# A decoder layer's attention: values six slots behind their scores

## The chip, the cores and the metric

The kernel runs on one core of a Trainium2 chip. The metric is the device time of one execution in microseconds. TensorE multiplies, VectorE (DVE), ScalarE (ACT) and GpSimd (POOL) work on elements, SyncE (SP) issues the DMAs.

## What is computed

One decoder layer over x (2 x 256 rows of 512): a selective scan, cross attention over 512 context rows and the 256 rows of x, and eight experts of which each row takes two, each step with a residual and a layer norm. The change touches the attention alone:

```python
q = rms_norm(latents @ Wq, q_norm_w)     # 32 heads of 128
k = rms_norm(kv @ Wk, k_norm_w)          # 8 key heads, kv = context and x
scores = einsum('bhgqd,bhkd->bhgqk', q, k) / sqrt(128)
out = einsum('bhgqk,bhkd->bhgqd', softmax(scores), v)
x = layernorm(x + out @ Wo)
```

## The kernel before

The products are made of fp16 pairs: each operand is split into a high and a low half, and three of the four products are summed. So one tile of scores is six matmuls (lines 1207 and 1210), one query or output-projection job twelve, one values job eighteen.

The attention goes over 8 groups (a key head with its 4 query heads), each of 16 slots (4 heads x 4 tiles of 128 rows). Group 0 is written out, groups 1 to 6 run in a loop of two turns with three groups each, group 7 is written out again. In slot s TensorE makes, in this order: the scores of slot s; a job that belongs to the slot, if any; and the values of the slot LAG = 5 before. The jobs of a group are: query products (`q_job`, line 1168) of heads 2 and 3 in slots 1 and 3 and of the next group's heads 0 and 1 in slots 9 and 13; the sums of squares that the query norm needs (`ss_job`, line 1178), in slots 2, 4, 11 and 15; and the output projection of the group before (`wo_job`, line 1192), one row tile each in slots 5 to 8. All jobs share one PSUM bank, PG. Slots 0, 10, 12 and 14 have no job, and those with a sum of squares only a short one; "light" is said of both.

What a slot's scores go through: VectorE takes the maximum (line 904) and makes the negative product for the exponent (line 911). ScalarE takes the exponential (654). VectorE makes the reciprocal of the sum (899). ScalarE writes the high half of the normed probabilities (638) in its next slot, and VectorE the low half (884) in the slot after that. SyncE then issues a transposing DMA (273) into one of four buffers `pt` (RING = 4), as soon as the low half is there and the values job that read the buffer last, of the job four before, is done (line 272). The values job waits for that DMA (1220). Scores use three PSUM rings, so those of slot n wait for the exponential of slot n - 3 (1202).

At the end of its slot s VectorE takes what TensorE's slot s + 1 leaves in PG: `wo_add` (894), `ss_evac` (878) or `q_low` (874). The last waits for ScalarE's `q_evac` (627 and 630), at the end of ScalarE's slot s. A `ss_job` waits for `q_low` and for the squares that `q_evac` writes. GpSimd makes the norm's factor from the sum (429) and splits the weights of the next group, four pieces of two instructions (373, 375) for the query weight in slots 4 to 7 (`A_AT`) and for the output weight in 10, 11, 13 and 14 (`B_AT`). `A_LD` and `B_LD` are the slots of SyncE's order in which the next weights are loaded behind a transposition. Every fourth slot ScalarE and VectorE take a finished head from the bank PO (`o_high` 644, `o_low` 889), and the next head's values wait for that.

After the last slot TensorE does the values that are still due between the last output projection's jobs, which then go to four banks.

Of the kernel before, what the change touches and what calls it, by code (L numbers as in the profile page):

```python
# [20 lines left out]
KVH, HD, GRP = 8, 128, 4  # L21
# [2 lines left out]
KT = KL // P  # L24
SLOTS = GRP * TT

LAG = 5
WO_AT = (5, 6, 7, 8)
Q_NEXT, Q_THIS = {9: 0, 13: 1}, {1: 2, 3: 3}
SS_NEXT, SS_THIS = {11: 0, 15: 1}, {2: 2, 4: 3}  # L30
A_AT, B_AT = (4, 5, 6, 7), (10, 11, 13, 14)
A_LD, B_LD = (8, 9, 10, 11), (0, 1, 2, 3)
RING = 4
NE = 8
RMS_EPS, LN_EPS = 1e-6, 1e-5
# [10 lines left out]
def decoder_layer(nc, xT, pieces, wx, wdt, dtb, alog, dskip, qnw, knw, wa, wb,  # L46
                  wg, bg, be, scratch, out):
    ctx = ExitStack()
    with ctx:
# [121 lines left out]
        def ring(n):  # L171

            bank = SR[:, n % 3 * 1024:n % 3 * 1024 + 1024]
            return bank[:, 0:KL], bank[:, 0:SC], bank[:, SC:KL]
# [293 lines left out]
        def _(act):  # L468
# [163 lines left out]
            def p_high(g, s, first=False):  # L632

                k, r = (s - 1) % SLOTS, (s - 1) % RING
                act.wait_ge(S["rl_done"], SLOTS * g + s)
                if not (first and s <= RING):
                    act.wait_ge(pt_ld[r], 16 * (4 * g + (s - 1) // RING))
                act.activation(phl[r][:, 0:KL], Pb[(s - 1) % RING], ACT.Copy, scale=rl[:, k:k + 1]).then_inc(S["p_hi"], 1)  # L638

            def o_high(n, s, free=None):  # L640
                act.wait_ge(S["pv_done"], n - LAG + 1)
                if free:
                    act.wait_ge(*free)
                act.activation(oT[0][:, (s // 4 - 2) % 4, :], PO[:, :], ACT.Copy).then_inc(S["o_hi"], 1)

            def slot(g, s, ph, first=False, final=False):
                n = SLOTS * g + s
                if s % 4 == 0 and not (first and s < 8):
                    o_high(n, s, (S["wo_mm"], 4 * g) if s == 8 and not first else None)
                act.wait_ge(S["negb_done"], n + 1)  # L650
                if not (first and s < RING):
                    act.wait_ge(S["p_lo"], n - RING + 1)
                h, t = s // 4, s % 4
                act.activation(Pb[s % RING], ring(ph + s)[0], ACT.Exp, scale=cq[:, h, t:t + 1],  # L654
                               bias=negb[:, s:s + 1], accum_out=lsum[:, s:s + 1]).then_inc(S["exp_done"], 1)
                if not (first and s == 0):
                    p_high(g, s, first)
                if s + 1 in Q_THIS and not (first and s + 1 == 1):
                    q_evac(g, Q_THIS[s + 1])
                if s + 1 in Q_NEXT and not final:  # L660
                    q_evac(g + 1, Q_NEXT[s + 1])
# [4 lines left out]
            for s in range(SLOTS):  # L666
                slot(0, s, 0, first=True)
# [4 lines left out]
            for s in range(SLOTS):  # L672
                slot(KVH - 1, s, 1, final=True)

            END = SLOTS * KVH
            p_high(KVH, 0)
            o_high(END, 0)
            for b in range(2):
                act.wait_ge(S["pv_done"], END - 2 + 2 * b)
                act.activation(oT[0][:, 3, b * SX:(b + 1) * SX], PO[:, b * SX:(b + 1) * SX], ACT.Copy)\  # L680
# [26 lines left out]
        def _(dve):  # L707
# [193 lines left out]
            def slot(g, s, ph, first=False, final=False):  # L901
                n = SLOTS * g + s
                dve.wait_ge(S["s_mm"], n + 1)
                dve.reduce_max(mx[:, s:s + 1], ring(ph + s)[0], AX.X).then_inc(S["mx_done"], 1)  # L904
                if not (first and s == 0):
                    recip(n, s)
                if s % 4 == 0:
                    dve.wait_ge(S["cq_done"], 4 * g + s // 4 + 1)
                dve.wait_ge(S["mx_done"], n + 1)

                dve.scalar_tensor_tensor(negb[:, s:s + 1], mx[:, s:s + 1], -1.0, cq[:, s // 4, s % 4:s % 4 + 1],  # L911
                                         ALU.mult, ALU.mult).then_inc(S["negb_done"], 1)
                if s % 4 == 0 and not (first and s < 8):
                    o_low(4 * g + s // 4 - 1, (s // 4 - 2) % 4)
                if not (first and s < 2):
                    p_low(n, s)
                if s + 1 in WO_AT and not first:
                    wo_add(g - 1, WO_AT.index(s + 1))
                if s + 1 in SS_THIS:
                    ss_evac(g, SS_THIS[s + 1])  # L920
                if s + 1 in SS_NEXT and not final:
                    ss_evac(g + 1, SS_NEXT[s + 1])
                if s + 1 in Q_THIS and not (first and s + 1 == 1):
                    q_low(g, Q_THIS[s + 1])
                if s + 1 in Q_NEXT and not final:
                    q_low(g + 1, Q_NEXT[s + 1])
# [14 lines left out]
            END = SLOTS * KVH  # L941
# [89 lines left out]
        def _(pe):  # L1031
# [182 lines left out]
            def values(g, s, first=False):  # L1214

                k4 = (s - LAG) % SLOTS
                past = (s - LAG) // SLOTS
                t, r = k4 % 4, k4 % RING
# [17 lines left out]
            def slot(g, s, ph, first=False, final=False):  # L1236
                n = SLOTS * g + s
                if first and s == 2:
                    pe.wait_ge(S["ss_read"], 2)
                scores(g, s, n, first, ph)  # L1240
                if s in SS_THIS:
                    ss_job(g, SS_THIS[s])
                if s in WO_AT and not first:
                    t = WO_AT.index(s)
                    if t == 0:
                        pe.wait_ge(S["ss_read"], 4 * g + 4)
                    else:
                        pe.wait_ge(S["wo_add"], 4 * g - 4 + t)
                    wo_job(g - 1, t)
                if s in Q_THIS and not (first and s == 1):  # L1250
                    pe.wait_ge(S["ss_read"], 4 * g + Q_THIS[s])
                    q_job(g, Q_THIS[s])
                if not final:
                    if s in Q_NEXT:
                        pe.wait_ge(S["ss_read"], 4 * g + 4 + Q_NEXT[s])
                        if Q_NEXT[s] == 0 and not first:
                            pe.wait_ge(S["wo_add"], 4 * g)
                        q_job(g + 1, Q_NEXT[s])
                    if s in SS_NEXT:
                        ss_job(g + 1, SS_NEXT[s])  # L1260
                if not (first and s < LAG):
                    values(g, s, first)
# [20 lines left out]

            END = SLOTS * KVH
            values(KVH, 0)
            pe.wait_ge(S["exp_done"], END - 1)
            for t in (0, 1):
                wo_job(KVH - 1, t, fbank[t], (0, 1))
            values(KVH, 1)
            values(KVH, 2)  # L1290
            pe.wait_ge(S["exp_done"], END)
            for t in (2, 3):
                wo_job(KVH - 1, t, fbank[t], (0, 1))
            for h in (2, 3):
                for t in (0, 1):
                    wo_job(KVH - 1, t, fbank[t], (h,))
            values(KVH, 3)
            values(KVH, 4)
            for t in (2, 3):
                wo_job(KVH - 1, t, fbank[t], (2,))  # L1300
            pe.wait_ge(S["o_lo"], 4 * KVH + 1)
# [94 lines left out]
```

## Time and profile before

| | us |
|---|---|
| median of 3 runs (lowest, highest) | 888.66 (888.41, 889.95) |
| the profiled execution | 887.96 |
| its span, first to last instruction | 886.2 |
| TensorE busy, share of the span | 754.5, 85% |
| VectorE busy | 616.4, 70% |
| ScalarE busy | 462.6, 52% |
| GpSimd busy | 406.1, 46% |

The attention's slots run from about 301 to 768 us. In the views below L1231 is line 1231 of the kernel; PEld is TensorE's weight load, which shows a stop more plainly than the matmuls, whose ends are modelled; RA and RB are the two arenas in which most tiles lie, PG, PO and SR the PSUM tensors. A transposition reads a buffer in RA or RB and writes one in RA. "[1.27 <-DMA RA<-RB]" means 1.27 us of idle time before the row, ended by the landing of such a DMA; "issue" means that the engine waited for nothing that the profile shows.

### The profile page before, as it was taken

How to read it: one execution, taken by the hardware profiler on the slowest of the kernel's cores; microseconds unless marked ns; L12 is line 12 of the kernel's file. 1: busy time of each engine (PE TensorE's matmuls, PEld its weight loads, DVE VectorE, ACT ScalarE, POOL GpSimd, SP SyncE). 2: the span in 40 equal slices, each digit the busy share in tenths (PEclk: the TensorE clock that was granted, in tenths of full speed). 3: DMA queues.
4: the chain of work that ended last, by engine and by line, in shares of the span. 5: the costliest groups of instructions: out<-in, count | busy, mean ns of one | idle time of the engine just before them, and what ended most of it. 6: DMA issues, size and time to landing. Idle time of an engine off the chain costs nothing.

```text
span 886.2 us, 15527 instructions
## 1 busy us (share of the span) xinstructions
PE 754.5 (85%) x5528; PEld 464.5 (52%) x5528; DVE 616.4 (70%) x950; ACT 462.6 (52%) x982; POOL 406.1 (46%) x347
## 2 busy tenths in 40 slices
PE   5057678877799989999989979999899999789995
PEld 2024344444444566666656656666566666544442
DVE  5867887889633487776767676677676777756666
ACT  4743365554334567566456565475565675622221
POOL 2955687777251145422432352254224326136881
PEclk7569798998999999999999999999999999999999
DMA  7600023000020469768667785697677777923211
GB/s 259 274 0 1 1 85 106 1 1 0 2 95 0 143 126 190 139 115 166 138 125 134 138 169 103 117 186 141 120 136 144 142 140 135 198 59 96 95 47 47
DMA packets 221106, 95.56 MB, mean 108 GB/s; under 512 B 204704, under 2 KB 204768, under 8 KB 220144
## 3 DMA queue, kind: packets, MB, share of 16 engines
q1 hardware_dynamic: 219088, 94.46, 49.2%
q8 instruction: 45, 0.74, 0.4%
q10 hardware_dynamic: 1952, 0.19, 0.2%
q14 instruction: 21, 0.17, 0.1%
HBM read 43.18 MB, written 1.11 MB: 50 GB/s over the span
## 4 chain that ended last, share of the span: by engine, by line
PE 59%; DVE 17%; DMA 9%; issue 7%; POOL 4%; ACT 3%; SPq 1%; DVEq 0%; POOLq 0%; ACTq 0%
PE PO L1231 9%; PE SR L1332 8%; PE PG L1192 8%; PE PG L1168 8%; DMA RA<-RB 6%; PE SR L1207 5%; PE PO L1051 5%; DVE SR L790 5%; PE PG L1051 4%; PE SR L1210 3%; PE SR L1051 3%; DVE mx L904 2%; DMA RA<-RA 2%; DVE RB L884 2%; PE PG L1178 2%
## 5 line engine op out<-in xcount | busy, mean ns | idle before, releaser
L654 ACT ACTIVATE RB<-SR,negb,cq 128x768 f32<-128x768 f32 x128 | 126.7, 990 | 127.2 <-DVE negb L911 125.6
L429 POOL TENSOR_TENSOR cq<-ssq,half 128x4 f32<-128x4 f32 x32 | 32.4, 1014 | 280.6 <-DVE ssq L878 280.6
L375 POOL TENSOR_TENSOR RB<-RB 128x512 f16<-128x512 f32 x96 | 127.1, 1324 | 8.0
L904 DVE TENSOR_REDUCE mx<-SR 128x1 f32<-128x768 f32 x128 | 121.5, 949 | 4.0 <-PE SR L1210 3.8
L1231 PE MATMUL PO<-RA,Vc_hi 128*128 128x128 f16 x1024 | 93.9, 221 | 24.9 <-DMA RA<-RB 20.2
L1231 PE MATMUL PO<-RA,RB 128*128 128x128 f16 x768 | 106.8, 221 | 0.0
L1207 PE MATMUL SR<-kTc_hi,RA 128*128 (+1 forms) x256 | 99.0, 387 | 4.0 <-issue 3.9
L1231 PEld LDWEIGHTS PO<-RA,Vc_hi 128*128 (+1 forms) x1024 | 72.6, 101 | 45.5 <-DMA RA<-RB 23.6
L373 POOL TENSOR_SCALAR RB<-RB 128x512 f16<-128x512 f32 x96 | 80.7, 841 | 22.1 <-PE SR L1332 14.0
L357 POOL TENSOR_TENSOR RB<-RB,Vc_lo 128x1024 f32<-128x1024 f32 x32 | 76.8, 2400 | 25.2 <-PE SR L1071 23.6
L1332 PE MATMUL SR<-RB 128*128 128x512 f16 x384 | 83.5, 379 | 2.8 <-DVE RB L817 1.7
L1051 PE MATMUL PO<-RA 128*128 128x512 f16 x192 | 57.9, 465 | 28.2 <-DVE RA L716 28.2
L1168 PE MATMUL PG<-RB 128*128 128x512 f16 x348 | 81.1, 384 | 0.0
L1192 PE MATMUL PG<-RB,RA 128*128 128x512 f16 x336 | 77.1, 379 | 0.0
L790 DVE TENSOR_TENSOR_SCAN SR<-SR,RB 128x1024 f32<-128x1024 f32 x32 | 73.2, 2288 | 3.3 <-POOL RB L357 3.3
L884 DVE SCALAR_TENSOR_TENSOR RB<-RB,rl 128x768 f16<-128x768 f32 x64 | 73.5, 1150 | 0.7 <-ACT RB L638 0.7
L874 DVE TENSOR_TENSOR RA<-PG,RA 128x512 f16<-128x512 f32 x29 | 20.1, 692 | 77.0 <-ACT RA L630 77.0
L884 DVE SCALAR_TENSOR_TENSOR RA<-RB,rl,RA 128x768 f16<-128x768 f32 x64 | 65.7, 1026 | 0.6 <-ACT RA L638 0.6
L1210 PE MATMUL SR<-RB,RA 128*128 (+1 forms) x384 | 64.3, 277 | 0.0
L1332 PEld LDWEIGHTS SR<-RB 128*128 128x128 f16 x384 | 37.4, 98 | 47.9 <-issue 3.5
L1231 PEld LDWEIGHTS PO<-RA,RB 128*128 (+1 forms) x768 | 59.8, 99 | 0.1
L638 ACT ACTIVATE RB<-RB,rl 128x768 f16<-128x768 f32 x64 | 59.1, 924 | 0.0
(171 smaller groups left out, 1399.1 us busy)
## 6 DMA issues: line engine op xcount, KB each, us to landing
RB<-wa SPq DMA_DIRECT2D x48, 256.0 KB, 4.3
RB<-wb SPq DMA_DIRECT2D x48, 256.0 KB, 3.9
RB<-scratch SPq DMA_DIRECT2D x16, 512.0 KB, 5.6
kTc_hi<-pieces SPq DMA_DIRECT2D x2, 1024.0 KB, 5.7
kTc_lo<-pieces SPq DMA_DIRECT2D x2, 1024.0 KB, 12.0
RA<-be SPq DMA_DIRECT2D x1, 2048.0 KB, 8.7
RB<-xT SPq DMA_DIRECT2D x4, 256.0 KB, 3.7
Vc_hi<-pieces SPq DMA_DIRECT2D x1, 1024.0 KB, 17.5
```

What stands on the lines that cost most here:

```text
L375: last = pool.tensor_tensor(w[1][:, c, :], f[:, c, :], w[0][:, c, :], ALU.subtract)
L654: act.activation(Pb[s % RING], ring(ph + s)[0], ACT.Exp, scale=cq[:, h, t:t + 1], bias=negb[:, s:s + 1], accum_out=lsum[:, s:s + 1]).then_ ...
L790: dve.tensor_tensor_scan(scn[c % 2], scn[c % 2], W[c], 0.0, ALU.mult, ALU.add).then_inc(S["h_ready"], 1)
L884: dve.scalar_tensor_tensor(phl[r][:, KL:2 * KL], Pb[r], rl[:, k:k + 1], phl[r][:, 0:KL], ALU.mult, ALU.subtract).then_inc(S["p_lo"], 1)
L904: dve.reduce_max(mx[:, s:s + 1], ring(ph + s)[0], AX.X).then_inc(S["mx_done"], 1)
L1051: last = pe.matmul(bank, src(a, c), pc[w][:, w0 + c, :], start=(m == 0), stop=(m == 11))
L1168: last = pe.matmul(bank[:, :], wA[w][:, c, h * HD:(h + 1) * HD], xh[a][:, c, :], start=(m == 0), stop=(m == 11))
L1192: last = pe.matmul(bank[:, :], oT[a][:, h, t * P:(t + 1) * P], wB[w][:, h, :], start=(h == 0 and (a, w) == PASS[0]), stop=(h == GRP - 1 an ...
L1207: pe.matmul(at_c, q[a][:, h, t * P:(t + 1) * P], kTc[w][:, g, b * SC:(b + 1) * SC], start=(m == 0), stop=(m == 2))
L1210: last = pe.matmul(at_x, q[a][:, h, t * P:(t + 1) * P], kTx[w][:, g, b * KX:(b + 1) * KX], start=(m == 0), stop=(m == 2))
L1231: last = pe.matmul(PO[:, t * P:(t + 1) * P], v, pt[r][:, a * KT + k, :], start=(m == 0), stop=(m == 3 * KT - 1))
L1332: last = pe.matmul(fbank[t], xh[a][:, c, t * P:(t + 1) * P], w[l][:, c, :], start=(m == 0), stop=(m == 11))
```

## The change

The values follow their scores by six slots instead of five, and each job stands one slot later, but for the sum of squares in slot 15. Heads are taken from PO in slots 1, 5, 9 and 13. `RING` stays 4. One more values job is left for the end of the attention. The number of instructions on each engine stays as it was.

```diff
--- before.py
+++ after.py
@@ -24,12 +24,12 @@
 KT = KL // P
 SLOTS = GRP * TT
 
-LAG = 5
-WO_AT = (5, 6, 7, 8)
-Q_NEXT, Q_THIS = {9: 0, 13: 1}, {1: 2, 3: 3}
-SS_NEXT, SS_THIS = {11: 0, 15: 1}, {2: 2, 4: 3}
-A_AT, B_AT = (4, 5, 6, 7), (10, 11, 13, 14)
-A_LD, B_LD = (8, 9, 10, 11), (0, 1, 2, 3)
+LAG = 6
+WO_AT = (6, 7, 8, 9)
+Q_NEXT, Q_THIS = {10: 0, 14: 1}, {2: 2, 4: 3}
+SS_NEXT, SS_THIS = {12: 0, 15: 1}, {3: 2, 5: 3}
+A_AT, B_AT = (5, 6, 7, 8), (11, 12, 14, 15)
+A_LD, B_LD = (9, 10, 11, 12), (0, 1, 2, 3)
 RING = 4
 NE = 8
 RMS_EPS, LN_EPS = 1e-6, 1e-5
@@ -645,8 +645,8 @@
 
             def slot(g, s, ph, first=False, final=False):
                 n = SLOTS * g + s
-                if s % 4 == 0 and not (first and s < 8):
-                    o_high(n, s, (S["wo_mm"], 4 * g) if s == 8 and not first else None)
+                if s % 4 == 1 and not (first and s < 9):
+                    o_high(n, s, (S["wo_mm"], 4 * g) if s == 9 and not first else None)
                 act.wait_ge(S["negb_done"], n + 1)
                 if not (first and s < RING):
                     act.wait_ge(S["p_lo"], n - RING + 1)
@@ -655,7 +655,7 @@
                                bias=negb[:, s:s + 1], accum_out=lsum[:, s:s + 1]).then_inc(S["exp_done"], 1)
                 if not (first and s == 0):
                     p_high(g, s, first)
-                if s + 1 in Q_THIS and not (first and s + 1 == 1):
+                if s + 1 in Q_THIS and not (first and s + 1 == 2):
                     q_evac(g, Q_THIS[s + 1])
                 if s + 1 in Q_NEXT and not final:
                     q_evac(g + 1, Q_NEXT[s + 1])
@@ -674,7 +674,7 @@
 
             END = SLOTS * KVH
             p_high(KVH, 0)
-            o_high(END, 0)
+            o_high(END + 1, 1)
             for b in range(2):
                 act.wait_ge(S["pv_done"], END - 2 + 2 * b)
                 act.activation(oT[0][:, 3, b * SX:(b + 1) * SX], PO[:, b * SX:(b + 1) * SX], ACT.Copy)\
@@ -910,7 +910,7 @@
 
                 dve.scalar_tensor_tensor(negb[:, s:s + 1], mx[:, s:s + 1], -1.0, cq[:, s // 4, s % 4:s % 4 + 1],
                                          ALU.mult, ALU.mult).then_inc(S["negb_done"], 1)
-                if s % 4 == 0 and not (first and s < 8):
+                if s % 4 == 1 and not (first and s < 9):
                     o_low(4 * g + s // 4 - 1, (s // 4 - 2) % 4)
                 if not (first and s < 2):
                     p_low(n, s)
@@ -920,7 +920,7 @@
                     ss_evac(g, SS_THIS[s + 1])
                 if s + 1 in SS_NEXT and not final:
                     ss_evac(g + 1, SS_NEXT[s + 1])
-                if s + 1 in Q_THIS and not (first and s + 1 == 1):
+                if s + 1 in Q_THIS and not (first and s + 1 == 2):
                     q_low(g, Q_THIS[s + 1])
                 if s + 1 in Q_NEXT and not final:
                     q_low(g + 1, Q_NEXT[s + 1])
@@ -1247,7 +1247,7 @@
                     else:
                         pe.wait_ge(S["wo_add"], 4 * g - 4 + t)
                     wo_job(g - 1, t)
-                if s in Q_THIS and not (first and s == 1):
+                if s in Q_THIS and not (first and s == 2):
                     pe.wait_ge(S["ss_read"], 4 * g + Q_THIS[s])
                     q_job(g, Q_THIS[s])
                 if not final:
@@ -1283,19 +1283,20 @@
 
             END = SLOTS * KVH
             values(KVH, 0)
+            values(KVH, 1)
             pe.wait_ge(S["exp_done"], END - 1)
             for t in (0, 1):
                 wo_job(KVH - 1, t, fbank[t], (0, 1))
-            values(KVH, 1)
             values(KVH, 2)
+            values(KVH, 3)
             pe.wait_ge(S["exp_done"], END)
             for t in (2, 3):
                 wo_job(KVH - 1, t, fbank[t], (0, 1))
             for h in (2, 3):
                 for t in (0, 1):
                     wo_job(KVH - 1, t, fbank[t], (h,))
-            values(KVH, 3)
             values(KVH, 4)
+            values(KVH, 5)
             for t in (2, 3):
                 wo_job(KVH - 1, t, fbank[t], (2,))
             pe.wait_ge(S["o_lo"], 4 * KVH + 1)
```

## Rows read from the trace of the kernel before

**Rows 1.** The page, part 1: busy us (share of the span) xinstructions.

```profile
PE 754.5 (85%) x5528; PEld 464.5 (52%) x5528; DVE 616.4 (70%) x950; ACT 462.6 (52%) x982; POOL 406.1 (46%) x347
```

**Rows 2.** Waits of TensorE's weight loads, 390 to 714: who waited for whom, total, times, longest.

```profile
PEld PO L1231 <- DMA RA<-RB: 17.8, 11, 2.9
PEld SR L1207 <- issue: 5.0, 5, 4.1
...
PEld PO L1231 <- DMA RA<-RA: 2.1, 2, 1.5
PEld SR L1210 <- issue: 1.7, 6, 0.3
PEld PG L1168 <- issue: 1.7, 6, 0.3
```

**Rows 3.** Chain of waits, group 3: start us, duration us, what.

```profile
505.47 2.60 PE PG L1168 x12
511.99 3.76 DMA RA<-RB
515.80 1.18 PE PO L1231 x18
517.95 2.60 PE PG L1168 x12
```

**Rows 4.** Timeline of weight loads, 505 to 518: start us, duration us, engine, line.

```profile
508.85 0.10 PEld L1207 LDWEIGHTS SR<-kTc_hi,RA 128*128 128x128 f16 x1
...
510.83 0.10 PEld L1207 LDWEIGHTS SR<-kTc_hi,RA 128*128 128x128 f16 x1
...
513.62 0.10 PEld L1207 LDWEIGHTS SR<-kTc_hi,RA 128*128 128x128 f16 x1
```

**Rows 5.** Waits of SyncE's own queue, 300 to 775.

```profile
SPq L273 <- DVE RB L884: 116.5, 58, 5.0
SPq L273 <- DVE RA L884: 109.4, 49, 14.1
```

**Rows 6.** Timeline of ScalarE, group 4, emptying the query bank; in brackets idle before, releaser.

```profile
571.61 0.60 ACT L627 ACTIVATE RA<-PG 128x512 f16<-128x512 f32 x1 [0.80 <-PE PG L1168]
...
584.11 0.60 ACT L627 ACTIVATE RA<-PG 128x512 f16<-128x512 f32 x1 [0.84 <-PE PG L1168]
...
596.59 0.60 ACT L627 ACTIVATE RA<-PG 128x512 f16<-128x512 f32 x1 [0.53 <-PE PG L1168]
```

**Rows 7.** Timeline of weight loads, group 2, slot 2.

```profile
413.81 0.97 PEld L1178 LDWEIGHTS PG<-ones,RA 128*128 128x128 f32 x8 [0.33 <-issue]
```

**Rows 8.** Timeline of VectorE, group 1, slots 9 and 12.

```profile
389.26 0.16 DVE L911 SCALAR_TENSOR_TENSOR negb<-mx,cq 128x1 f32<-128x1 f32 x1
...
395.45 0.76 DVE L911 SCALAR_TENSOR_TENSOR negb<-mx,cq 128x1 f32<-128x1 f32 x1
```

**Rows 9.** Timeline of GpSimd, group 1.

```profile
395.04 1.16 POOL L375 TENSOR_TENSOR RB<-RB 128x512 f16<-128x512 f32 x1
...
405.54 1.02 POOL L429 TENSOR_TENSOR cq<-ssq,half 128x4 f32<-128x4 f32 x1 [4.93 <-DVE ssq L878]
...
408.00 1.16 POOL L375 TENSOR_TENSOR RB<-RB 128x512 f16<-128x512 f32 x1
```

**Rows 10.** Waits of weight loads, 300 to 350 (group 0).

```profile
PEld PO L1231 <- DMA RA<-RA: 1.8, 1, 1.8
...
PEld PO L1231 <- DMA RA<-RB: 1.3, 1, 1.3
```

**Rows 11.** Waits of weight loads, 714 to 771 (group 7).

```profile
PEld PO L1231 <- DMA RA<-RB: 4.4, 4, 1.9
PEld PO L1231 <- issue: 1.9, 2, 1.1
```

**Rows 12.** Windows: stretch, its length, busy us by engine, granted clock, DMA share, GB/s.

```profile
398.00:411.00 13.00, 11.77 (x119) 8.41 (x118) 10.03 (x19) 8.86 (x16) 6.07 (x6) 1.00 1.02 201
```

**Rows 13.** Timeline of matmuls behind the attention loop.

```profile
783.58 1.47 PE L1192 MATMUL SR<-RB,RA 128*128 128x512 f16 x6 [1.53 <-DVE RA L950]
```

## The prediction

> **What bounds the kernel now.** The page's first part comes first: TensorE is busy 85% of the span [rows 1], no other engine comes near, so only what stops TensorE counts. The view of waits, cut to TensorE's weight loads and to 390 to 714 us (attention groups 1 to 6), shows what stops it there. Thirteen times it stands ahead of a values job (line 1231) until a transposing DMA lands, 17.8 + 2.1 = 19.9 us. The other large entry is one stop of 4.1 us by "issue" ahead of a scores job, where the loop goes back; and there are many pieces of 0.2 to 0.3 us called issue [rows 2]. Those at lines 1207, 1210 and 1168 are TensorE at the lower of its two clocks, 1.2 instead of 2.4 GHz, behind a stop of 2.9 us twice and behind the loop's return once.
>
> The chain of waits in group 3 then shows one such stop whole. The query job of slot 9 runs at 505.47 and ends at 508.07. The transposition of job 7 is issued at 511.99, 3.92 us behind it, takes 3.76 us, and its values start at 515.80. The next query job, of slot 13, comes 12.48 us after the first [rows 3]. The timeline gives TensorE's own pitch: 1.98 us for a slot with scores and values alone, 2.79 us with a sum of squares (0.81 us more) [rows 4], and 2.60 us more with a query job. Four slots with one sum and one query job are 4 x 1.98 + 0.81 + 2.60 = 11.33 us; the stop costs 12.48 - 11.33 = 1.15 us. It follows from the order on VectorE. VectorE's slot 8 ends with the low half of the query job of TensorE's slot 9; the low half of job 7's probabilities stands behind it, in VectorE's slot 9; the values are wanted in slot 12, with three light slots between.
>
> **The change part by part.**
> *Values one slot later, all jobs one slot later.* The query job is now in slot 10, and the job whose probabilities stand behind it is job 8, wanted in slot 14, behind that slot's own query job. The transposition lands 3.92 + 3.76 = 7.68 us after the query job's end; it is wanted 11.33 us after. The slack was about -1.1 us and becomes 3.65 us. Even the long waits (2.9 us [rows 2]) fit. The second run of light slots (query job in 14, next in 2, job 12 wanted in 18) is the same sum. So I take all thirteen waits as gone: 19.9 us less about 0.1 each, which such a job shows anyway (1.15 lost of a wait of 1.27), is 18.5 us. With the two stops of 2.9 us goes the lower clock behind them: 1.7 + 1.7 us for lines 1210 and 1168 in twelve pieces, two of them (0.6) the loop's, and 0.5 for line 1207: 3.3 us [rows 2]. The loop's own 4.1 us stays.
>
> *Four buffers of turned probabilities kept.* A transposition now waits for the values job that TensorE does in the same slot in which VectorE makes the low half. SyncE's waits before a transposition were all on VectorE and none on TensorE [rows 5]. With the change values end 1.2 us after the query job in such a slot, and the low half is done 3.9 us after it: 2.7 us to spare. In output-projection slots VectorE first adds the product and then has its own slot; by my estimate 2.9 us against 1.2. I take 0. Behind the waiting transposition stand the next one and the weight loads in SyncE's queue; a delay up to the 3.65 us of slack costs nothing, beyond it one for one.
>
> *The sum of squares in slot 15 stays.* It stood two slots behind its query job, now one. One slot behind, such a sum shows 0.33 us of idle [rows 7], since it waits until ScalarE and VectorE have emptied the bank. And ScalarE will be late there. From one emptying of the query bank to its readiness for the next it took 584.11 - 0.84 - 571.61 = 11.66 us [rows 6]; the idle 0.84 existed only because TensorE had stopped. Against 11.33 us it is 0.33 us late. The new wait at slot 15 is 0.33 + 0.33 = 0.66 us. Bounds: 0 and 2 us (the stop removed and the idle together).
>
> *The next light stretch.* ScalarE's readiness took 596.59 - 0.53 - 584.11 = 11.95 us there [rows 6]. In it VectorE's product for the exponent (line 911) is held until GpSimd's subtraction is over: 0.76 us instead of 0.16, ending at 396.21 as GpSimd's row ends at 396.20 [rows 8, 9]. In slots 15 to 1 GpSimd had one piece of the output weight [rows 9]; now it has two, at 14 and 15, and it starts a slot nearer to the query job. I add one more block of 0.6 us: 12.55. ScalarE is then ready 0.33 + 12.55 = 12.88 us after the query job's end, TensorE arrives after 11.33 + 0.66 = 11.99: the sum of slot 3 waits 0.9 us more. Bounds: 0.3 (no block) and 1.5 (two blocks). After it only two slots follow until the query job of slot 4, with TensorE slower than ScalarE; there nothing carries over.
> The row shows the block; the Trainium skill ("SBUF — State Buffer", on the shared port pair) says why: VectorE with two SBUF inputs and GpSimd hold it as an exclusive lock for a whole instruction. The trace agrees here. By that rule each further piece can hold VectorE again; without it the one block would be chance, and the time 3 us lower (5 x 0.6).
>
> These waits come in groups 1 to 6 for slot 15 (6 x 0.66 = 4.0 us) and in five groups for slot 3 (group 4 starts behind the loop's return, group 1 is in the next item): 5 x 0.9 = 4.5. Together 8.5 us come back.
>
> *Group 0.* It has waits of 1.8 and 1.3 us [rows 10], but no output projection, so ScalarE and VectorE pace it. Values start a slot later, the query job with them. Bounds 0 and 3.1; I take 1.2.
>
> *Group 7 and the end.* There no query jobs follow slot 9, and TensorE waits on VectorE's pace and transpositions (4.4 and 1.9 us [rows 11]). The last output projection comes one light slot later, +1.98 us; behind it VectorE has one slot fewer (some 2.0 us). The same transposition, of job 11, opens the block behind the loop. I take 0, bounds -2 and +2. What stands behind, the wait at 783.58 [rows 13], isn't touched. All moved weight loads keep their distance to the jobs (the B loads stay at slots 0 to 3; GpSimd wants them from slot 11): 0.
>
> Sum: 18.5 + 3.3 + 1.2 - 8.5 = 14.5 us. The profiled execution took 887.96 us (span 886.2, 1.8 around it): 873.5 us. The median of the runs is 0.7 higher, 888.66; so I say 874.2 us.
>
> **The rivals.**
> *Nothing is given back.* If ScalarE keeps pace and the second block falls on nothing, only 0.33 us at each slot 15 remains, 2 us: 21 us gained, 867.7. For: TensorE's light stretch is only 3% shorter than ScalarE's. Against: the idle of 0.84 and 0.53 us [rows 6] is less than the stop taken away.
> *The light stretches stay as long as they are.* ScalarE, VectorE or the DMA engines pace them: in 398 to 411 us the DMA share is 1.02 [rows 12], full. Then only what was longer than the usual wait goes: 19.9 - 13 x 1.27 = 3.4, and 3.3 of clock: 882. For: that full share. Against: it empties in the output-projection slots, and 3.65 us of slack covers it.
> *The wait moves to the buffer.* Transpositions held by the fourth buffer land as late as before: 888.7, no change. It needs TensorE's values more than 2.7 us behind VectorE's low half for a start, and 3.65 more; rows 5 speak against it.
> *Slower: ScalarE's lateness stays.* Its place is the three sums of squares one slot behind a query job (15, 3 and 5). If ScalarE doesn't catch up between slots 2 and 4, each waits; the point is at (18.5 + 3.3 + 1.2) / 6 = 3.8 us a group, 1.3 us a sum. At 1.6 us a sum it gives back 28.8, some 5.8 more than is gained: 894. For: two slots of slack turned into one. Against: TensorE needs 1.98 x 2 + 2.60 + 0.81 = 7.4 us there, ScalarE two slots of some 2.1 and the emptying.
>
> **How the numbers follow.** The forecast 0.50, with its own range 871 to 878 from the bounds of slots 15 and 3; nothing given back 0.15; stretches as long 0.22; buffer or no effect 0.07; slower 0.06. A measurement of this kernel tells about 0.2% (1.8 us) from no change. Faster 0.87, same 0.07, slower 0.06. The range for 8 in 10 takes in most of the two rivals at the sides: 868.5 to 882.
>
> **What would show it.** Waits of line 1231 on DMAs from 390 us on near 0; TensorE's clock full in groups 2 and 5; the distance of query jobs 10 and 14 about 11.3 us; line 1178 idle 0.7 us in slot 15 and 1.2 in slot 3, ended by ScalarE or VectorE; line 911 blocked twice behind slot 15. SyncE's transpositions waiting on line 1231 would show the buffer rival. It is wrong if values still wait for DMAs, or if line 1178 waits over 1.3 us in each of the three slots.

## The result, and the profile after

| | before | after |
|---|---|---|
| median (lowest, highest), us | 888.55 (888.41, 889.95), 4 runs | 869.16 (868.44, 870.91), 4 runs |
| ratio to before, 95% interval | | 0.9765 (0.9733 to 0.9797) |
| the profiled execution, us | 887.96 | 870.91 |
| its span, us | 886.2 | 869.1 |

The change makes the kernel faster: by 2.35% by the ratio of the table (2.0 to 2.7%), by 19.4 us (2.2%) by the medians, and by 17.05 us between the two profiled executions. The profiled one of after was the slowest of its four, 1.75 us above their median, and that of before was 0.6 us below its own; this is the whole of the difference between 19.4 and 17.05. The rest of this text compares traces, and goes by 17.05. Two executions of a kernel below took 1029 and 3142 us where its others took 884 to 896; the medians and ratios leave them out.

The page of the kernel after, parts 1, 4 and 5:

```profile
PE 750.3 (86%) x5528; PEld 464.4 (53%) x5528; DVE 625.2 (72%) x950; ACT 460.6 (53%) x982; POOL 403.3 (46%) x347
...
PE 51%; DVE 24%; issue 11%; ACT 6%; POOL 5%; DMA 1%; DVEq 0%; SPq 0%; ACTq 0%; POOLq 0%
...
L1231 PE MATMUL PO<-RA,Vc_hi 128*128 128x128 f16 x1024 | 93.2, 220 | 5.8 <-DVE RA L889 2.8
```

The same two lines of the page of before, part 4 and L1231:

```profile
PE 59%; DVE 17%; DMA 9%; issue 7%; POOL 4%; ACT 3%; SPq 1%; DVEq 0%; POOLq 0%; ACTq 0%
...
L1231 PE MATMUL PO<-RA,Vc_hi 128*128 128x128 f16 x1024 | 93.9, 221 | 24.9 <-DMA RA<-RB 20.2
```

Part 1 hardly moves [rows 1]. The idle time ahead of the values falls from 24.9 to 5.8 us. In the chain that ended last the DMAs drop from 9% to 1%, but TensorE's share falls too, 59% to 51%, and VectorE's rises from 17% to 24% and ScalarE's from 3% to 6%. So the wait for transpositions went away and something of VectorE and ScalarE took a part of its place.

Which part, the waits of the weight loads of after show, for 390 to 720 us (groups 1 to 6; whose wait, for whom, total, times, longest); they answer [rows 2]:

```profile
PEld PG L1178 <- issue: 8.2, 18, 0.7
PEld SR L1207 <- issue: 4.4, 3, 4.0
PEld SR L1210 <- issue: 0.6, 2, 0.3
```

No values job waits for a DMA. The pieces of line 1168 and four of the six of line 1210, TensorE at 1.2 GHz behind a stop, are gone as well: the stops of 2.9 us don't occur, and the granted clock is 1.00 in every group but the one with the loop's return. What grew are the waits of the sums of squares (L1178): 18 of them, 8.2 us. The view of before, 390 to 720 us, has nine:

```profile
PEld PG L1178 <- issue: 3.0, 9, 0.3
```

A tenth of 0.33 us, of slot 4 in group 7, lies behind that window at 727.15; its counterpart in after (711.20) is within. So 8.2 us stand against 3.3. The timeline of after has the three that follow group 1's query jobs, in slot 15 and in slots 3 and 5 behind it:

```profile
400.81 0.97 PEld L1178 LDWEIGHTS PG<-ones,RA 128*128 128x128 f32 x8 [0.40 <-issue]
...
412.82 0.97 PEld L1178 LDWEIGHTS PG<-ones,RA 128*128 128x128 f32 x8 [0.71 <-issue]
...
420.50 0.97 PEld L1178 LDWEIGHTS PG<-ones,RA 128*128 128x128 f32 x8 [0.33 <-issue]
```

The view calls these waits "issue". The chain of waits of after, 410 to 414 us, shows what they are, here for the one of 0.71 us: ScalarE (L630) and then VectorE (L874) empty the bank PG, and the sum follows at once.

```profile
411.42 0.50 ACT RA L630
...
412.01 0.70 DVE RA L874
...
412.85 1.02 PE PG L1178 x8
```

The query jobs of slot 10 (9 in before) give each group's length. From the chain of waits of after:

```profile
384.79 2.60 PE PG L1168 x12
...
441.83 2.60 PE PG L1168 x12
...
498.86 2.60 PE PG L1168 x12
...
561.52 2.60 PE PG L1168 x12
...
618.55 2.60 PE PG L1168 x12
...
675.58 2.60 PE PG L1168 x12
```

Four of the five distances are 57.03 or 57.04; the third, 62.66, has the loop's return in it. In before the same distances are 58.96, 62.65, 63.51, 58.62 and 61.76: no two alike, since in most light stretches the transposition came 1.2 to 1.7 us late and in two of them 2.9; the third distance has the loop's return here too. The change takes away the scatter with the wait.

### The profile page after: what moved, and what is told of

Read it like the earlier page. It is cut to its first block, busy times and chain, and to the rows that moved or that the text cites. A ratio compares the mean times of both kernels' runs of the same rounds, so it can differ in the third digit from the quotient of the medians.

```text
span 869.1 us, 15527 instructions
## 1 busy us (share of the span) xinstructions
PE 750.3 (86%) x5528; PEld 464.4 (53%) x5528; DVE 625.2 (72%) x950; ACT 460.6 (53%) x982; POOL 403.3 (46%) x347
## 3 DMA queue, kind: packets, MB, share of 16 engines
HBM read 43.18 MB, written 1.11 MB: 51 GB/s over the span
## 4 chain that ended last, share of the span: by engine, by line
PE 51%; DVE 24%; issue 11%; ACT 6%; POOL 5%; DMA 1%; DVEq 0%; SPq 0%; ACTq 0%; POOLq 0%
PE SR L1333 8%; PE PG L1192 8%; PE PO L1231 6%; DVE mx L904 6%; PE PO L1051 5%; DVE SR L790 5%; PE PG L1168 4%; PE SR L1207 4%; PE PG L1051 4%; PE SR L1051 3%; PE SR L1210 2%; DVE RA L884 2%; DVE RB L884 2%; PE PG L1178 2%; POOL RB L357 1%
## 5 line engine op out<-in xcount | busy, mean ns | idle before, releaser
L375 POOL TENSOR_TENSOR RB<-RB 128x512 f16<-128x512 f32 x96 | 128.9, 1343 | 8.0
L1231 PE MATMUL PO<-RA,RB 128*128 128x128 f16 x768 | 106.4, 220 | 0.0
L1231 PE MATMUL PO<-RA,Vc_hi 128*128 128x128 f16 x1024 | 93.2, 220 | 5.8 <-DVE RA L889 2.8
L373 POOL TENSOR_SCALAR RB<-RB 128x512 f16<-128x512 f32 x96 | 76.2, 793 | 22.1 <-PE SR L1333 14.0
L1231 PEld LDWEIGHTS PO<-RA,Vc_hi 128*128 (+1 forms) x1024 | 74.0, 101 | 21.3 <-issue 3.3
L884 DVE SCALAR_TENSOR_TENSOR RB<-RB,rl 128x768 f16<-128x768 f32 x64 | 81.9, 1281 | 0.7 <-ACT RB L638 0.7
L1168 PE MATMUL PG<-RB 128*128 128x512 f16 x348 | 79.8, 379 | 1.9 <-POOL RB L375 1.5
L884 DVE SCALAR_TENSOR_TENSOR RA<-RB,rl,RA 128x768 f16<-128x768 f32 x64 | 69.6, 1088 | 0.6 <-ACT RA L638 0.6
L1231 PEld LDWEIGHTS PO<-RA,RB 128*128 (+1 forms) x768 | 59.6, 98 | 0.1
L638 ACT ACTIVATE RA<-RB,rl 128x768 f16<-128x768 f32 x64 | 59.1, 924 | 0.0
```

The lines of the kernel that those rows point to most:

```text
L375: last = pool.tensor_tensor(w[1][:, c, :], f[:, c, :], w[0][:, c, :], ALU.subtract)
L884: dve.scalar_tensor_tensor(phl[r][:, KL:2 * KL], Pb[r], rl[:, k:k + 1], phl[r][:, 0:KL], ALU.mult, ALU.subtract).then_inc(S["p_lo"], 1)
L1168: last = pe.matmul(bank[:, :], wA[w][:, c, h * HD:(h + 1) * HD], xh[a][:, c, :], start=(m == 0), stop=(m == 11))
L1231: last = pe.matmul(PO[:, t * P:(t + 1) * P], v, pt[r][:, a * KT + k, :], start=(m == 0), stop=(m == 3 * KT - 1))
```

## Experiments

Each is one edit of the kernel after, unless it says otherwise, and each diff shows only the lines that matter. Ratios are to the kernel before, run on the same chip. The kernel after itself was run again beside three of them (pieces early, the sum in slot 0, and both edits together), as the yardstick.

**The kernel after once more.**

> The changed kernel once more, on the chip of the three runs beside it. 0.976 to 0.980 of the kernel before; in groups 1 to 6 the sums of squares idle 0.40 us in slot 15, 0.70 in slot 3 and 0.33 in slot 5, query job to query job 57.0 us.

Median 872.82 us, ratio 0.9789 (0.9757 to 0.982); profiled 868.64. Its runs spread from 868.64 at a mean granted clock of 0.944 to 875.29 at 0.934. The profile repeats that of after: a group of 57.02 us (440.23 to 497.25), 8.1 us in 18 waits at L1178. This is as expected. So small effects below are read from distances in the trace rather than from medians.

**The jobs moved, the values left five slots behind.** The end of the attention is that of before again; its lines are left out here.

```diff
-LAG = 6
+LAG = 5
-                if s % 4 == 1 and not (first and s < 9):
+                if s % 4 == 0 and not (first and s < 8):
```

> All jobs one slot later as in the change, but the values stay five slots behind. Theory A (the longer distance of the values does it): the transposition behind the query job of slot 10 lands 7.7 us after that job, and its values are wanted in slot 13, about 1.1 + 2.0 + 2.8 + 0.9 = 6.8 us after it, so line 1231 still waits on DMAs about 1 us twice a group, and the time is 886 to 891 us. Theory B (the moved jobs do it, by falling on other slots than the late transposition): the waits on DMAs are gone and the time is 868 to 876 us.

Median 927.17 us, ratio 1.0437 (1.04 to 1.0474). Waits for DMAs stay (16.5 us in 9 waits of the weight loads, 390 to 720 us), so theory A has the better of it on that point; but the kernel is 36 us above the upper end of theory A's range, and further above B's. The page's line for the values, a row of their wait and the row of VectorE that ends it, in slots 8 and 9 of group 2:

```profile
L1231 PE MATMUL PO<-RA,Vc_hi 128*128 128x128 f16 x1024 | 97.2, 223 | 43.2 <-DVE RA L889 33.9
...
452.83 0.60 ACT L644 ACTIVATE RA<-PO 128x512 f16<-128x512 f32 x1 [5.51 <-PE PG L1192]
453.45 0.69 DVE L889 TENSOR_TENSOR RA<-PO,RA 128x512 f16<-128x512 f32 x1 [3.43 <-ACT RA L644]
454.29 0.38 PE L1231 MATMUL PO<-RA,Vc_hi 128*128 128x128 f16 x4 [1.56 <-DVE RA L889]
```

This is a wait that neither theory had. (Idle time that ends with two releasers close together can be put down to either: the wait at 402.3 us is a DMA's for the weight load and L889's for the matmul. The one shown has no DMA in it.) Every fourth values job opens a new head in PO, and so waits until ScalarE (L644) and VectorE (L889) have taken the old one. In both kernels a query job or an output projection stands right ahead of it in the same slot (slots 9, 13, 1, 5 in before; 10, 14, 2, 6 in after) and covers this. With the jobs moved alone, the opening values are in 9, 13, 1 and 5 and the query jobs in 10, 14, 2 and 4; and in slot 8 ScalarE waits for the last output projection, now in slot 9 right ahead of the values. The page's idle time at this line grew by 18.3 us, 24.9 to 43.2, about half of the 35 us between the profiled executions (923.34 and 887.96). The sums wait more too (6.6 us), and pieces at 1.2 GHz came back; what the rest is, was not followed up.

**The query jobs 13, 2 and 4 back at 13, 1 and 3, with their sums at 2 and 4.**

```diff
-Q_NEXT, Q_THIS = {10: 0, 14: 1}, {2: 2, 4: 3}
-SS_NEXT, SS_THIS = {12: 0, 15: 1}, {3: 2, 5: 3}
+Q_NEXT, Q_THIS = {10: 0, 13: 1}, {1: 2, 3: 3}
+SS_NEXT, SS_THIS = {12: 0, 15: 1}, {2: 2, 4: 3}
```

The tests for the first group follow it; they are left out here.

> Values six slots behind, but the query jobs of slots 2, 4 and 14 stay at 1, 3 and 13, with sums of squares at 2, 4 and 15. Theory A (any distance of six takes the DMA waits away, and a sum only waits where it stands one slot behind its query job): no DMA waits at line 1231 from group 1 on, no idle ahead of the sum in slot 15, 0.4 to 1.0 us in slot 2; time within 1.5 us of the changed kernel (868 to 871). Theory B (ScalarE and VectorE pace the light stretches, and three light slots between two query jobs leave them further behind): the idle of slot 2 is above 1.2 us and the time 872 us or more.

Median 883.83 us, ratio 0.9938 (0.9912 to 0.9965): most of the gain is lost. Again the values wait, by the page 23.3 us, 20.4 of it ended by L889, and from 390 to 720 us never for a DMA. This fits the reading above: the opening values of slots 14 and 2 lost their query job. Both theories had reckoned with the sums of squares only, so their reasons fall, although the time is within B's range; the sums wait 0.3 us at most, not the 1.2 that B asks for in slot 2.

**Only the query job of slot 14 at 13.** This run was made to test that reading by itself.

```diff
-Q_NEXT, Q_THIS = {10: 0, 14: 1}, {2: 2, 4: 3}
+Q_NEXT, Q_THIS = {10: 0, 13: 1}, {2: 2, 4: 3}
```

> The changed kernel with one query job alone, that of slot 14, moved back to slot 13. Theory A (a head's hand-over): VectorE takes a finished head in its slot 13, now right behind the low half of that query job, and the values of slot 14, which open the next head, wait for it without a job ahead of them, 1.7 to 2.1 us once a group; the idle of slot 15 goes. Net 1.3 to 1.7 us a group, 9 to 12 us slower than the changed kernel. Theory B (the earlier run with three query jobs moved back lost its 14 us by shorter light stretches for ScalarE, spread over the jobs): no wait near 2 us in slot 14, less than 5 us slower.

Median 877.68 us, ratio 0.9868 (0.9822 to 0.9914). Waits of the weight loads, 390 to 720, and VectorE's and TensorE's rows ahead of the values of slot 14 in group 2 (456 to 460 us):

```profile
PEld PO L1231 <- issue: 11.9, 6, 2.0
...
456.63 0.69 DVE L874 TENSOR_TENSOR RA<-PG,RA 128x512 f16<-128x512 f32 x1 [2.03 <-ACT RA L630]
...
458.30 0.68 DVE L889 TENSOR_TENSOR RA<-PO,RA 128x512 f16<-128x512 f32 x1
...
459.13 0.38 PE L1231 MATMUL PO<-RA,Vc_hi 128*128 128x128 f16 x4 [1.74 <-DVE RA L889]
```

One wait of 2.0 us in each of six groups, all ahead of the opening values of slot 14. It isn't the query bank alone: the bank is emptied first (L874), then VectorE does a slot's maximum, and only then the head (L889). Against after, 2.0 us a group come and 0.40 (slot 15) and 0.38 (slot 3, 0.71 to 0.33) go, 1.2 us; the distance of query jobs 10 grew from 57.03 to 58.17 (443.48 to 501.65). So the wait of theory A is shown, in its place and size. Its price was put too high: 1.14 us a group instead of 1.3 to 1.7, and some 7 us by the ratios (0.9868 against 0.9789 for after) instead of 9 to 12.

**The sums of squares behind the values of their slot.**

```diff
-                if s in SS_THIS:
-                    ss_job(g, SS_THIS[s])
...
-                    if s in SS_NEXT:
-                        ss_job(g + 1, SS_NEXT[s])
                 if not (first and s < LAG):
                     values(g, s, first)
+                if s in SS_THIS:
+                    ss_job(g, SS_THIS[s])
+                if s in SS_NEXT and not final:
+                    ss_job(g + 1, SS_NEXT[s])
```

> The changed kernel with each sum of squares behind the values of its slot instead of ahead of them. Theory A (the 9.4 us of idle ahead of line 1178, 21 times 0.33 to 0.71, are there only because the sum stands 2.0 us behind its query job, and ScalarE and VectorE are ready after 2.3 to 2.7): 1.1 us more distance takes nearly all of it away, 860 to 862.5 us. Theory B (ScalarE and VectorE pace the stretch from slot 10 to slot 2, 23.4 us against TensorE's 22.7): what is taken away comes back as waits for exponentials or at the sum of slot 3; only slots 3 and 5 gain, some 2 to 4 us, 865 to 867.5 us.

Median 863.87 us, ratio 0.9726 (0.9688 to 0.9763); profiled 863.58. The waits of L1178 are gone from 390 to 720 us:

```profile
PEld SR L1207 <- issue: 3.6, 2, 3.4
PEld PO L1231 <- issue: 1.1, 5, 0.2
PEld PG L1168 <- DVE ssq L878: 0.8, 4, 0.2
```

Groups are 55.94 us long instead of 57.03 (440.93 to 496.87). Six of them make 6.5 us: the 8.2 us of waits less the 1.1 and 0.8 that are new at L1231 and L1168. The median lies between the two theories' ranges. The mechanism is A's, since nothing comes back as a wait for exponentials and slot 15 gains too.

**The same edit on the kernel before.**

> The kernel before, values five slots behind, with each sum of squares behind the values of its slot. Theory A (DMA waits and idle ahead of sums are separate losses): only the 0.33 us at two sums a group go, the DMA waits of line 1231 in groups 1 to 6 stay near 20 us: 3 to 5 us faster than the kernel before (883.5 to 886). Theory B (TensorE's whole light stretch is paced by the late transposition, so what is saved returns as a longer wait): within 1.5 us of the kernel before.

Median 891.13 us of ten runs, ratio 1.0011 (0.9978 to 1.0044): no change by the medians. But seven of the ten had a granted clock of 0.935 or less, while the kernel before had about 0.94 beside them. At like clocks this kernel is 2 to 5 us faster (884.83 at 0.943 against 886.68 to 888.16 at 0.942, 884.21 at 0.940 against 887.20 to 889.23, 893.28 at 0.931 against 895.64 at 0.930 and 895.04 at 0.932). The waits of the profiled execution (884.21), 390 to 720:

```profile
PEld PO L1231 <- DMA RA<-RB: 17.0, 12, 2.6
PEld SR L1207 <- issue: 3.9, 3, 3.3
PEld PO L1231 <- DMA RA<-RA: 1.9, 2, 1.3
```

The sums wait no more, and values wait for DMAs nearly as before: 18.9 us in 14 waits, 19.9 in 13 before [rows 2]. The distances of query jobs show where the gain is. From slot 1 of group 2 to slot 9 behind it, the part with the sums of slots 2 and 4, it is 33.10 us (409.38 to 442.48), where before has 33.63 (409.19 to 442.82); the same 33.10 and 33.63 come again three groups later. That is 0.53 us for two sums; for the ten of them that wait in before it makes some 2.7 us, an estimate. This is theory A: the idle time of those sums was a loss of its own. The light stretches are as long as they were, 12.50 us in group 3 (502.86 to 515.36) for 12.48 [rows 3]. This doesn't say that the late transposition swallowed a gain there: the sums of slots 11 and 15 stand two slots behind their query jobs in before and have no wait in its timeline, so the edit took nothing away there. Whether time saved in such a stretch would come back as a longer wait is not tested. In after, the same edit is worth 6 to 7 us at like clocks (861.55 at 0.944 and 863.58 at 0.940 for 868.64 and 870.61), since there three sums a group wait, one of them 0.7 us.

**Six buffers for turned probabilities instead of four.** The two extra ones lie where a table for the experts lies, which is loaded behind the last values.

```diff
-                if not (first and s < RING):
-                    sp.wait_ge(S["pv_done"], n - RING + 1)
-                sp.dma_start_transpose(pt[s % RING], phl[s % RING]).then_inc(pt_ld[s % RING], 16)
+                if not (first and s < NPT):
+                    sp.wait_ge(S["pv_done"], n - NPT + 1)
+                sp.dma_start_transpose(pt[(SLOTS * ph + s) % NPT], phl[s % RING]).then_inc(pt_ld[s % RING], 16)
```

> The changed kernel with six buffers of turned probabilities instead of four; the room for two is the experts' bias, whose load moves behind the last values. Theory A (the 33.9 us that SyncE waited for TensorE's values before transpositions are covered by the slack of 3.65 us): SyncE's waits on line 1231 are gone, TensorE's waits are the same, time within 1.7 us of the changed kernel (867.5 to 871). Theory B (the fourth buffer holds transpositions back so that they cost time at group 0, group 7 or the end): 866 us or less.

Median 870.34 us, ratio 0.9781 (0.9757 to 0.9805), no different from after. SyncE's queue in after, 300 to 775 us:

```profile
SPq L273 <- DVE RA L884: 90.9, 48, 14.8
SPq L273 <- DVE RB L884: 81.3, 54, 5.5
SPq L272 <- PE PO L1231: 33.9, 31, 2.9
```

With six buffers (line 276 there is line 273 in after; the third wait is that of the table's load):

```profile
SPq L276 <- DVE RB L889: 106.2, 56, 5.5
SPq L276 <- DVE RA L889: 97.7, 49, 15.5
SPq L291 <- PE PO L1236: 7.4, 1, 7.4
```

In after, SyncE does wait for TensorE's values, 31 times and up to 2.9 us. With six buffers it never does, and TensorE's waits are those of after all the same. The buffer's wait is real and costs nothing. That it stays within the slack of 3.65 us is the prediction's reason, and the longest wait, 2.9 us, fits it. The ratio is within theory A's range and far from B's.

**The fourth piece of the output weight split in slot 14, not 15, the third in 13.** `B_AT = (11, 12, 13, 14)`.

> The changed kernel with the third piece of the output weight split in GpSimd's slot 13 instead of 14, so that one piece instead of two falls on slots 15 to 1. Theory A (the second piece holds VectorE once more, 0.45 us on the way to ScalarE's readiness for the query job of slot 2): the idle of slot 3 falls from 0.70 to 0.33 to 0.45 us, in all 1.5 to 2.5 us faster than the changed kernel, if the third piece harms nothing before slot 14. Theory B (the blocks aren't on that way, ScalarE is late for its own pace): the idle of slot 3 stays at 0.70, time the same.

Median 869.2 us, ratio 0.9746 (0.9718 to 0.9774). The wait in slot 3 shrinks from 0.71 to 0.55 us, the group from 57.03 to 56.88 (440.72 to 497.60). So GpSimd's second piece behind slot 14 costs 0.15 us a group, about 1 us in all. Both theories miss: A had 0.33 to 0.45 us for the wait and 1.5 to 2.5 us for the time, B no change in either.

**The sum of slot 15 in slot 0.**

```diff
-SS_NEXT, SS_THIS = {12: 0, 15: 1}, {3: 2, 5: 3}
+SS_NEXT, SS_THIS = {12: 0, 16: 1}, {3: 2, 5: 3}
+                if s == 0 and not first:
+                    ss_job(g, 1)
```

> The changed kernel with the sum of squares of slot 15 one slot later, two behind its query job. Theory A (ScalarE and VectorE need 23.4 us from slot 10's query job to slot 2's, TensorE 22.7, so lateness only moves): the 0.40 us of slot 15 goes, the idle of slot 3 grows by 0.3 to 0.4, time within 1 us of the changed kernel. Theory B (each idle is its own, from the distance alone): 2 to 2.7 us faster.

Median 872.6 us, ratio 0.979 (0.9752 to 0.9827). Groups are 56.50 us (440.38 to 496.88), 0.53 shorter than in after: the 0.40 of slot 15 is gone, and the wait in slot 3 is 0.57 us instead of 0.71, where theory A had it grow. Up to there this is theory B. But the group with the loop's return is 66.83 instead of 62.66 (496.88 to 563.71). The timeline of the weight loads there, and the window behind the return (length, busy us by engine, granted clock, DMA share, GB/s):

```profile
517.77 0.10 PEld L1207 LDWEIGHTS SR<-kTc_hi,RA 128*128 128x128 f16 x1 [4.17 <-issue]
...
522.22 0.10 PEld L1210 LDWEIGHTS SR<-RB,RA 128*128 128x128 f16 x1 [3.04 <-issue]
...
515.00:525.00 10.00, 4.46 (x23) 3.35 (x24) 2.07 (x6) 2.69 (x4) 0.42 (x1) 0.63 0.80 133
```

A second stop of 3.04 us stands behind the loop's own, ahead of the moved sum. It and the lower clock behind it eat the gain of the other groups, so B's time doesn't come. What the stop is the trace doesn't say, and it stays open.

**Sums last and pieces early together.** Both edits above.

> Sums of squares behind the values of their slot, and the third piece of the output weight in slot 13: a version meant to beat the changed kernel. With the sums alone the distance of groups was 55.9 us against 55.6 of TensorE's own work, so at most 0.3 us a group is left: 6 to 9 us faster than the changed kernel. If the split mattered there, query jobs would stand at 55.6 to 55.7 us.

Median 862.08 us, ratio 0.9671 (0.9634 to 0.9707); profiled 860.48. This is the best version and beats both kernels, after by some 1.2% on the same chip (862.08 against 872.82), and by 8.2 us, 0.9%, at like clocks (860.48 at 0.945 against 868.64 at 0.944). TensorE's waits from 390 to 720 us, and part 4 of its page:

```profile
PEld SR L1207 <- issue: 3.1, 1, 3.1
PEld PO L1231 <- issue: 1.1, 5, 0.2
...
PE 68%; DVE 15%; issue 6%; POOL 5%; ACT 2%; DMA 1%; SPq 0%; DVEq 0%; POOLq 0%; ACTq 0%
```

TensorE's share of the chain is 68% now, above that of before. Its query jobs of slots 10 and 14 are 11.37 us apart, where the prediction had 11.33 for TensorE's own work. Whether it is better than sums last alone isn't settled: the intervals overlap, and the groups differ by 0.09 us (55.85, 439.73 to 495.58, against 55.94). They are not at the 55.6 to 55.7 us that would have spoken for the split.

## Why the prediction was right and where it wasn't

It gave 14.5 us between profiled executions; the traces have 17.05. As a time it said 874.2 us, with 871 to 878 for its own mechanism and 868.5 to 882 for everything: the median of 869.16 is below the first, and the ratio of 0.9765, which of 888.66 us makes 867.8, is below the second as well. The direction, the mechanism and the order of the parts hold. One term of the sum was mis-sized and more than makes up the miss between the traces: the 8.5 us that the sums of squares were to give back. They gave back about 5.

*The waits for transpositions, 18.5 us, and the clock, 3.3.* Right. No DMA wait is left in groups 1 to 6, and the granted clock is full in groups 2 and 5. The 19.9 us are gone from the view; the 1.4 that the prediction took off them is its own estimate, which no view shows by itself. The entries of the two views give 3.4 for the pieces at lines 1207, 1210 and 1168.

*The give-back, 8.5 us.* This is the term that failed. L1178 waits for 8.2 us instead of 3.3, so 4.9 came back (5.2 by the two views as they stand). The places are those that the prediction named (six in slot 15, the next in slot 3), the sizes aren't: 0.40 us for 0.66, and 0.70 for 1.2. By item, slot 15 gave back 2.4 us (forecast 4.0) and slot 3 1.8 us (forecast 4.5). The other 0.7 are two waits of 0.33 that before hadn't, since a wait for a DMA came right ahead of these sums (1.50 us at 474.56 for the sum at 476.45) and covered theirs; the prediction didn't count them. ScalarE's rows of after from group 1 on, emptying the query bank of slots 10, 14 and 2, show why:

```profile
387.42 0.60 ACT L627 ACTIVATE RA<-PG 128x512 f16<-128x512 f32 x1 [0.88 <-PE PG L1168]
...
398.83 0.58 ACT L627 ACTIVATE RA<-PG 128x512 f16<-128x512 f32 x1
...
410.84 0.58 ACT L627 ACTIVATE RA<-PG 128x512 f16<-128x512 f32 x1
```

No bracket at the second and third: ScalarE has no idle time there and comes late, as forecast. But from one to the next it needs 11.41 us, not the 11.66 that came from [rows 6], and then 12.01, not 12.55. In slot 15 it is 0.04 to 0.08 us late instead of 0.33. In slot 3 its lateness adds up to 0.08 + 12.01 - (11.37 + 0.40) = 0.32 us, and with the 0.33 of such a sum 0.65, seen 0.71 (11.37 is TensorE's own distance of the two query jobs, 0.40 the wait in slot 15). Two steps went wrong:

- The pace of ScalarE was taken as the distance less the idle time at its last row. That counts every other hold-up in the stretch as ScalarE's own work. While TensorE stands still ahead of the values, the next scores are late, and ScalarE with them. Such a distance is an upper bound. That this is the whole 0.25 us is argued, not shown, and the rows leave a rival. The stretch of [rows 6] held a product for the exponent as well (the row below, of before, group 4), and in after's first stretch (394.40 and 396.83 us) none is held; GpSimd's pieces meet the low half there. Either could be the 0.25. The run with the sum in slot 0 points to the held product in the second stretch: no product is held there, and ScalarE's distance is 11.48 us (397.91 to 409.39) instead of 12.01, though TensorE's 0.40 us of idle are gone from it too.

```profile
580.57 0.75 DVE L911 SCALAR_TENSOR_TENSOR negb<-mx,cq 128x1 f32<-128x1 f32 x1
```

- The second GpSimd piece was priced as a whole block on the path, 0.6 us. The run with the pieces a slot earlier shows 0.15. VectorE's rows of after, and the last one of the run with the pieces early, say where the block falls:

```profile
405.72 0.76 DVE L911 SCALAR_TENSOR_TENSOR negb<-mx,cq 128x1 f32<-128x1 f32 x1
406.40 1.45 DVE L884 SCALAR_TENSOR_TENSOR RB<-RB,rl 128x768 f16<-128x768 f32 x1
```

```profile
405.45 1.01 DVE L884 SCALAR_TENSOR_TENSOR RB<-RB,rl 128x768 f16<-128x768 f32 x1
```

The product for the exponent, on which ScalarE waits, was held once (0.76 us, 0.16 unheld [rows 8]), and not twice, as the prediction's signs had it. The second piece held the low half (1.45 us, 1.01 without it), whose transposition has 3.65 us of slack; of the 0.44 us by which it moved what stands behind it on VectorE, 0.15 reached TensorE. GpSimd's rows grow too (L375 1.74 us for 1.16 at 395.20 and 407.13). The prediction drew on the Trainium skill, page "SBUF — State Buffer" (section "SBUF: two separate sides"), for the port pair as a lock held for a whole instruction. The trace agrees that VectorE is held (0.76 us for 0.16); what the hold costs is another matter, and by these rows depends on which instruction it hits.

*The light stretches don't stay as long as they were.* The rival with the full DMA engines has fallen: in 398 to 411 us of after the DMA share is 1.11 (1.02 before) [rows 12], and no values job waits.

*The buffer.* "Costs nothing" is right, "SyncE never waits on TensorE" is wrong. In output-projection slots it had VectorE's low half 1.7 us behind TensorE's values, by an estimate, and took the wait as nothing. SyncE waited 31 times for the values, up to 2.9 us. Two buffers more change nothing.

*Group 0, group 7 and the end.* Up to the query job of slot 10 in group 1 the gain is 1.8 us, with 1.2 forecast: the job starts at 384.79 us for 383.86, but one slot of 1.98 us later in the order, in an attention that started 0.75 us later. Behind the last output projection in the loop of slots, 0.9 us are lost, in waits of the last values (2.19 at 743.39, 2.00 at 755.34), within the bounds given. The later start of 0.7 us has nothing to do with the change.

So the ledger of the traces is 18.5 + 3.4 - 4.9 = 17.0 us by the views of waits, where the distances of query jobs, from the first of group 1's light stretch to the last in group 7, give 16.9; then + 1.8 - 0.9 - 0.7 makes 17.1, for the 17.05 measured. The forecast was 2.5 us short: 3.6 by the give-back and 0.6 by group 0, less the 0.9 and 0.7 at the end and the start that it had at nothing. That these errors partly cancel is luck.

*What it didn't see at all.* The opening values of a head need a long job ahead of them. The change moves values and jobs together and keeps that, so the number is untouched. But the prediction weighed neither, and two experiments were built on the same blind spot: one came out 36 us above the slower theory's range, the other lost most of the gain.

## What to carry to other kernels

Treat a hand-over between engines as slack: the time from issue to landing against the slots in between. Where it is negative by less than a slot's work, a slot more of lag can remove the whole wait, as here, and the hand-over with the next smallest slack sets what is given back; here that was the sum of squares one slot behind its query job, cured by one place in the slot's order. An edit is worth the idle time that stands where it acts: placing the sums last was worth 0.53 us a group before the change, where two short waits of sums stood, and 1.09 us after it, where three stood. And to see it at all, compare distances in the trace or runs at like clocks: the medians showed no change. Before a job is moved alone, look for what it covers: a job whose own slack is ample may be the only cover of another bank's hand-over.

## What the runs showed of the hardware

The loop's return stops TensorE for 3.1 to 4.2 us in each of these kernels, and the granted clock of the ten us around it was 0.66 in after, 0.63 in the kernel with two stops. Runs of one kernel spread by up to 1.3% (884.21 to 895.63 us for the kernel before with its sums last), and the spread goes with the mean granted clock: the kernel after took 868.64 us at 0.944, 870.61 and 871.22 at 0.940, 874.42 at 0.935 and 875.29 at 0.934. So 0.01 of granted clock goes with some 7 us here, as much as most of the edits tried, and runs at like clocks tell more than medians. That the clock is the cause isn't shown: the two go together. GpSimd and VectorE slow each other where they meet: in after, 0.6 us on a VectorE row of 0.16 (405.72 us), nearly 1 us on one of 1.01 (397.62), and 0.6 on a GpSimd row of 1.16 (407.13).
